# The first 32 tokens of a recurrent layer prepared ahead of the other 96 of their tile, with other places for setup and drain work

**Trace summary.** The page is one execution under the profiler, slowest core; times in us unless marked ns, Lnnn a source line. Parts: engine busy times, 40 slices in busy tenths (PEclk is TensorE's granted clock), DMA queues, the critical chain, the costliest instruction groups (busy, mean ns, idle before and its releaser), DMA issues.

```text
span 661.7 us, 21798 instructions
## 1 busy us (share of the span) xinstructions
PE 526.2 (80%) x7164; PEld 403.7 (61%) x7164; DVE 530.4 (80%) x3050; ACT 485.2 (73%) x3656; POOL 300.2 (45%) x535
## 2 busy tenths in 40 slices
PE   4677788888878888887888888888888888888673
PEld 3565666666666666665666666666666666666552
DVE  5556888888888888888888888888888888877877
ACT  3677777777777777777777777777777777777651
POOL 3433444544444455444444544445444444544333
PEclk9999999855555555555555655555555555555555
DMA  7000000000000000000000000000000000000000
GB/s 191 17 2 6 11 2 11 9 11 10 10 7 5 10 11 9 10 10 5 7 10 11 10 11 9 6 7 10 9 11 9 11 1 11 10 10 9 10 2 12
DMA packets 15174, 8.87 MB, mean 13 GB/s; under 512 B 1298, under 2 KB 14932, under 8 KB 15060
## 3 DMA queue, kind: packets, MB, share of 16 engines
q1 hardware_dynamic: 15060, 7.48, 4.0%
HBM read 3.41 MB, written 2.10 MB: 8 GB/s over the span
## 4 chain that ended last, share of the span: by engine, by line
PE 59%; ACT 33%; issue 4%; DVE 2%; POOL 1%; DMA 1%; SPq 0%; DVEq 0%; ACTq 0%
PE U L1066 15%; PE ZP L1070 13%; ACT guess L457 10%; PE DN L1066 8%; PE Z L1066 8%; ACT HF L446 7%; ACT h_near L447 6%; PE TA L1066 5%; PE TA L1176 5%; PE Z L1070 3%; PE DN L1176 2%; PE ZP L1066 1%; ACT xn_hi L462 1%; ACT pre_g L474 1%; ACT post_a_hi L462 1%
## 5 line engine op out<-in xcount | busy, mean ns | idle before, releaser
L1066 PEld LDWEIGHTS Z<-guess,wh_parts 128*128 128x128 bf16 x3069 | 162.7, 106 | 216.0 <-issue 178.9
L457 ACT ACTIVATE guess<-ZP 128x4 f16<-128x4 f32 x1023 | 176.9, 173 | 134.2 <-PE ZP L1070 132.3
L1070 PE MATMUL ZP<-h_near,wh_low 128*128 128x4 f16 x1023 | 168.1, 164 | 109.7 <-ACT h_near L447 104.3
L560 DVE TENSOR_TENSOR h_lo<-HF,guess 128x4 f16<-128x4 f32 x1024 | 164.9, 161 | 112.6 <-ACT HF L446 95.8
L1066 PE MATMUL Z<-guess,wh_parts 128*128 128x4 f16 x3069 | 227.4, 167 | 0.0
L447 ACT ACTIVATE h_near<-Z 128x4 f16<-128x4 f32 x1024 | 173.4, 169 | 0.0
L1070 PE MATMUL Z<-h_lo,wh_low 128*128 128x4 f16 x1023 | 167.8, 164 | 0.0
L446 ACT ACTIVATE HF<-Z 128x4 f32<-128x4 f32 x1024 | 161.8, 158 | 0.0
L1093 PEld LDWEIGHTS <-wh_low 128*128 128x128 f16 x1023 | 140.8, 138 | 7.8
L1105 PEld LDWEIGHTS <-wh_low 128*128 128x128 f16 x1023 | 106.6, 104 | 0.0
L356 POOL TENSOR_TENSOR pre_g_parts<-pre_g,pre_g_parts 128x256 f16<-128x256 f32 x62 | 43.6, 703 | 43.6 <-ACT pre_g L474 43.6
(11 more groups left out here) (277 smaller groups left out, 1278.3 us busy)
## 6 DMA issues: line engine op xcount, KB each, us to landing
result<-X SPq DMA_DIRECT2D x32, 64.0 KB, 1.5
emb_before<-emb SPq DMA_DIRECT2D x30, 62.0 KB
X<-x SPq DMA_DIRECT2D x3, 512.0 KB, 7.5
emb_before<-emb SPq DMA_DIRECT2D x30, 2.0 KB
X<-x SPq DMA_DIRECT2D x1, 448.0 KB, 4.9
w<-w_up_t SPq DMA_DIRECT2D x1, 256.0 KB, 2.7
w<-w_down_t SPq DMA_DIRECT2D x1, 256.0 KB, 3.4
wmats<-window_mats SPq DMA_DIRECT2D x1, 192.0 KB, 5.1
```

Source lines behind the costliest of these rows:

```text
L457: nc.scalar.activation(guess[par][:, cols], (Z[par] if first else ZP)[:, cols], ACT.Tanh).then_inc(guess_ready, 1)
L560: nc.vector.tensor_tensor(h_lo[par][:, cols], HF[:, cols], guess[par][:, cols], ALU.subtract).then_inc(hlo_ready, 1)
L1066: return nc.tensor.matmul(dst, stationary, moving, start=start, stop=stop, skip_group_check=True)
L1070: return nc.tensor.add_instruction(mybir.InstMatmult(name=nc.get_next_instruction_name(), start_tensor_calc=start, stop_tensor_calc=stop, ...
```

**Starting point.**

| what | us |
|---|---|
| time, median of 3 runs (663.34 to 663.68) | 663.56 |
| the profiled execution | 663.45 |
| its span in the trace | 661.7 |
| first guess of the recurrence starts | 16.09 |
| last guess starts | 637.33 |
| last write to X by VectorE ends, at about | 659.7 |
| busy PE / DVE / ACT / POOL | 526.2 / 530.4 / 485.2 / 300.2 |

**Reference program.**

```python
x = x + 0.5 * ternary_ffn(layernorm(x))     # ternary weights, gelu, a norm before each product
xi = einsum('btd,hd->bth', layernorm(x), Wi) + bi
h = tanh(xi[t] + h @ Wh.T + bh)             # a scan over 1024 steps
x = x + h
x = x + 0.5 * ternary_ffn(layernorm(x))
x = x + 0.5 * (layernorm(h2) * ln_g + ln_b) # of the mixture layer, what the kernel has to form
x = x + trajectories(layernorm(x))          # differences of tokens, softmax over 64 guides, 8-step window
x = x + 0.5 * (layernorm(...) * ln_g + ln_b)
```

**Patch.** In round -1 only the first 32 tokens (`FIRST`, 8 steps) go through transpose, split, input product and clamp; their sums lie in a free part of the bank Z[1]. The other 96 are transposed into U[0] and follow within steps 0 to 7 of round 0, and are added to ZP ahead of step 7. Weight preparation, the statistics of tile 1 and the sum of the biases stand at other places in the queues of ScalarE and VectorE. In the drain, the Gram products of the last tile have a bank of their own and stand ahead of four of the down products; ScalarE makes the copy x2; for the last tile the reciprocal length is one power on GpSimd, the product with the guides is one fp32 product instead of three of fp16 parts, and several places in the drain order differ. The diff is cut to its core.

```diff
+SOON = 8
+FIRST = SOON * BATCH
...
-            third_last_end = {1: 1, 3: 6.1, 4: 9.1, 5: 9.15, 6: 9.2, 7: 9.3, 8: 41.1, 9: 41.2, 10: 41.25}
+            third_last_end = {1: 1, 3: 6.1, 4: 9.1, 5: 9.15, 6: 9.2, 7: 9.3, 8: 40.4, 9: 41.15, 10: 41.2}
...
-            second_last_end = {0: 41.35, 1: 55.5, 3: 56.1, 4: 59.2, 5: 61.6, 6: 59.3, 7: 59.5, 8: 60.2, 9: 68.5,
+            second_last_end = {0: 41.45, 1: 57.2, 3: 57.3, 4: 59.2, 5: 61.6, 6: 59.35, 7: 59.5, 8: 59.6, 9: 68.5,
                                10: 68.6}
-            final = {19: 41.4, 17: 55.3, 18: 55.4}
+            final = {13: 41.1, 14: 41.2, 16: 43, 15: 43.45, 17: 55.05, 18: 55.1, 19: 41.4, 21: 49.5, 31: 59.1}
+            final_end = {1: 59.25, 2: 59.3}
...
+        def sums(r, par, k):
+
+            if r == 0 and k < SOON:
+                return Z[1][:, P + BATCH * k:P + BATCH * k + BATCH]
+            return Z[par][:, BATCH * k:BATCH * k + BATCH]
+
...
-                if k == 13 and traj:
+                if k == 14 and traj and is_last(r):
+                    root(irec[:], magc[:], p_mhalf[:], "magc", "irec", n_b)
...
                     nc.scalar.activation(wsign[:, 0, :], w32[:, 0, :], ACT.Sign).then_inc(S["sign"], 1)
+                if k == 3 and pre:
+                    high(F["pre"]["a_hi"][:], T_pre, "prexsT", "prea_hi", n_pre)
+                if k == 3 and r == -1:
                     act.wait_ge(S["in_down"], 16)
                     nc.scalar.activation(wtmp[:, 1, :], w32[:, 1, :], ACT.Abs,
                                          accum_out=absum[:, 1:2]).then_inc(S["abs_down"], 1)
-                if k == 3 and pre:
-                    high(F["pre"]["a_hi"][:], T_pre, "prexsT", "prea_hi", n_pre)
-                if k == 3 and r == -1:
...
                     high(F["post"]["a_hi"][:], post_T(r), "postxsT", "posta_hi", n_a)
+                if k == 9 and first and r == TILES:
...
                 if k == 11 and pre:
                     gelu_full("pre", n_pre, 1)
...
-                if k == 25 and pre:
-                    high(xn_hi[:], T, "xnT", "xnhi", n_pre)
+                if k == 25 and pre and r < 0:
+                    high(xn_hi[:, 0:FIRST], T[:, 0:FIRST], "xnT", "xnhi", 1)
+                if k == 0 and r == 0:
+                    high(xn_hi[:, FIRST:P], U[0][:, FIRST:P], "xnT", "xnhi", 2)
+                if k == 25 and pre and r >= 0:
+                    high(xn_hi[:], T, "xnT", "xnhi", n_pre + 1)
                 if k == 27 and traj and is_last(r):
-                    high(ex_hi[0:GUIDES, :], ZP[0:GUIDES, 0:P], "exT", "exhi", 1)
+                    high(ex32[:], ZP[0:GUIDES, 0:P], "exT", "exhi", 1)
...
                         low(fp["a_lo"][:], T_pre, fp["a_hi"][:], "prea_hi", "prea_lo", 1)
+                        up_weights(1)
+                    if k == 7:
+                        split_high()
                     if k == 9:
-                        thresholds(1)
-                        down_weights(0)
                         g_low("pre", 1, 0)
                     if k == 10:
+                        thresholds(1)
                         g_low("pre", 1, 1)
+                        down_weights(0)
+                    if k == 18:
                         down_weights(1)
-                    if k == 18:
-                        split_high()
+                        sum_biases()
+                    if k == 22:
                         split_rest(0)
-                    if k == 21:
+                    if k == 24:
+                        split_rest(1)
+                        split_rest(2)
+                    if k == 27:
                         dve.wait_ge(S["in_x1"], 16)
                         stats(fp["bn"], tile_of(1), "prebn")
-                        split_rest(1)
-                    if k == 22:
                         aggr_pair(fp, "premv", 0, 2)
-                        split_rest(2)
                         aggr_pair(fp, "premv", 1, 2)
-                    if k == 25:
+                if r == 0:
+                    if k == 0:
                         ffn_den("pre", 2)
                         ffn_scale("pre", 2)
-                    if k == 27:
+                    if k == 1:
                         normalise(fp["xs"][:], tile_of(1), fp["mv"][:, 0, 0:1], fp["scale"][:], "prescale", "prexs", 2)
-                if r == 0:
-                    if k == 1:
+                    if k == 2:
+                        low(xn_lo[:, FIRST:P], U[0][:, FIRST:P], xn_hi[:, FIRST:P], "xnhi", "xnlo", 2)
+                    if k == 5:
+                        clamped(xi16[:, FIRST:P], Z[0][:, FIRST:P], 2)
+                    if k == 4:
                         stats(fp["bn"], tile_of(2), "prebn")
-                    if k == 2:
+                    if k == 5:
                         aggr_pair(fp, "premv", 0, 3)
                         aggr_pair(fp, "premv", 1, 3)
...
+                    after(dve, "mag2", n_b)
+                    nc.vector.tensor_scalar(magc[:], mag2[:], MAG_EPS * MAG_EPS, None, ALU.max).then_inc(S["magc"], 1)
+                if k == 14 and traj and not is_last(r):
                     after(dve, "mag", n_b)
                     nc.vector.tensor_scalar(magc[:], mag[:], MAG_EPS, None, ALU.max).then_inc(S["magc"], 1)
-                if k == 14 and traj:
+                if k == 14 and traj and not is_last(r):
                     after(dve, "magc", n_b)
                     nc.vector.reciprocal(irec[:], magc[:]).then_inc(S["irec"], 1)
                 if k == (15 if is_last(r) else 14) and traj:
                     after(dve, "irec", n_b)
-                    nc.vector.tensor_scalar(imag[:], mag[:], MAG_EPS, irec[:], ALU.is_gt,
+                    length, least = (mag2, MAG_EPS * MAG_EPS) if is_last(r) else (mag, MAG_EPS)
+                    nc.vector.tensor_scalar(imag[:], length[:], least, irec[:], ALU.is_gt,
                                             ALU.mult).then_inc(S["imag"], 1)
                 if k == (17 if is_last(r) else 15) and traj:
...
+                        after(dve, "x2", r)
...
-                    if pre:
-                        after(dve, "xi", n_pre)
-                        nc.vector.tensor_scalar(xi16[:], Z[1 - par][:, 0:P], HALF_MAX, -HALF_MAX, ALU.min,
-                                                ALU.max).then_inc(S["xi16"], 1)
+                    if pre and r < 0:
+                        clamped(xi16[:, 0:FIRST], Z[1][:, P:P + FIRST], 1)
+                    if pre and r >= 0:
+                        clamped(xi16[:], Z[1 - par][:, 0:P], n_pre + 1)
...
                 dve.wait_ge(S["in_r"], 32)
                 nc.vector.tensor_scalar(wh_low[:], rw32[:, 1, :], HALF_MAX, -HALF_MAX, ALU.min,
...
+
+                dve.wait_ge(S["in_b1"], 32)
+                nc.vector.tensor_tensor(bias[:], rbias1[0:1, 0, :], rbias1[0:1, 1, :], ALU.add).then_inc(S["tern"], 1)
 
...
 
                 if r == 0:
                     pe.wait_ge(S["xi16"], 1)
...
             def ahead_step(r, par, k):
 
                 cols = slice(BATCH * k, BATCH * k + BATCH)
                 side, last = before(par, k)
...
@@ -1142,34 +1188,35 @@
                 def products(half, part, which):
                     for b in (2 * half, 2 * half + 1):
                         if which == "down":
-                            done = mm(d[:, 0:P], g[:, b, part, :], down_w[:, b * D:b * D + D], s == "pre" and b + part == 0, False)
+                            done = mm(d[:, 0:P], g[:, b, part, :], down_w[:, b * D:b * D + D], b + part == 0, False)
                         else:
                             done = mm(q[:, (1 + part) * P:(2 + part) * P], g[:, b, 0, :], g[:, b, part, :],
                                       b + part == 0, False)
                     return done
 
+                if s == "post":
+                    after(pe, "x2", TILES)
                 after(pe, s + "ghi", 1)
                 products(0, 0, "gram")
                 if s == "post":
                     products(0, 0, "down")
                 after(pe, s + "ghi", 2)
                 products(1, 0, "gram")
+                after(pe, s + "glo0", n)
+                products(0, 1, "gram")
                 if s == "post":
                     products(1, 0, "down")
-                else:
-                    pe.wait_ge(S["tern"], 3)
-                    products(0, 0, "down")
-                after(pe, s + "glo0", n)
-                products(0, 1, "gram")
-                products(0, 1, "down")
                 after(pe, s + "glo1", n)
-                if s == "post":
-                    products(1, 1, "down")
                 products(1, 1, "gram").then_inc(S[s + "gram"], 1)
                 if s == "pre":
                     pe.wait_ge(S["tern"], 4)
+                    products(0, 0, "down")
+                    products(0, 1, "down")
+                    pe.wait_ge(S["tern"], 5)
                     products(1, 0, "down")
-                    products(1, 1, "down").then_inc(S["down"], 1)
```

(133 more changed lines are left out.)

12 lines of the change are left out of this document (4 added, 8 removed).

**Predicted.** The serial recurrence's 621 us were to stand, so only setup and drain could move the time. Setup 1.6 us, minus 0.2 in the first steps, plus drain 0.95 made 2.35 us saved: 661.2 us, range 660.0 to 662.7.

**After the run.** About level: a run takes 0.18% less time than it did.

The changed kernel takes 662.16 us (median of 17 runs, 662.05 to 662.26) against 663.40 us (17 runs beside it), 1.24 us less: a ratio of 0.9982, with a 95% interval of 0.9975 to 0.9989. The profiled execution took 662.26 us, with a span of 660.4 us against 661.7 us.

What follows compares the result with a forecast made beforehand.

Steps and rivals of the forecast that it cites:

- The recurrence stands: Middle of the kernel: the serial recurrence at 0.607 us a step gains no operation in steady rounds, so its 621 us stand.
- the 0.2 charged: First eight steps: the other 96 tokens fill gaps and tile 1's statistics stand close to the clamp, costing 0.2 us.
- Absolute values of w_down behind the split of the activations: Setup, ScalarE: with the split placed first, the up products, the gelu and everything behind them start about 0.65 us earlier.
- Statistics of tile 1 and weight copies out of the way: Setup, between the feed-forward layer's end and its own statistics: this work comes later, taking off about 0.45 us.
- 32 columns instead of 128: Setup: transpose, split, five products and clamp work on fewer columns, estimated at 0.5 us for all of them.
- Four products behind the sum of squares: Drain: with four of the last tile's 16 products put behind it, the sum of squares starts about 0.4 us earlier.
- The reciprocal length out of a VectorE queue: Drain: the last tile's reciprocal length leaves a queue of VectorE work, for about 0.4 us.
- No low part of the exponentials: Drain: the low part of the exponentials, 0.15 us on the chain, goes away.
- the way to the other side: Setup: in-order queues catch on a wait placed too early, costing the setup's gain and about 1 us more, for 664.2 us.

**Why the prediction was right in the setup and wrong in the drain.**

The prediction was 661.2 us: no change in the recurrence, 1.6 us less in the setup, 0.2 us lost in the first steps, 0.95 us less in the drain. The kernel took 662.16 us, inside the range of 660.0 to 662.7, and faster as forecast, but the saving was 1.24 us and not 2.35, and 0.18% falls short of the 0.2% that was given a chance of 0.81. The range was wide enough to hold a drain whose sign was wrong.

**The main cause of the outcome.** The setup saves 1.74 us, and the drain, which was to save 0.95 us, costs 0.45 us in the trace: 22.81 us from the last guess to the last write to X, against 22.36. With the setup of before, the changed drain alone was 0.76 us slower than the kernel before (664.09 against 663.33 us), 0.44 us of it between the first and the last instruction. What turns the drain's gain into a loss is an order: the window products and the window scale of the last tile but one were moved behind the guides' product on TensorE and in front of v, the last tile's influence, on VectorE. v starts 0.95 us after its product is done, where before it started 0.04 us after. These two places alone, put into the kernel before, made it 0.95 us slower; put back in the changed kernel, they bring its drain from 22.81 to 22.32 us.

That is 0.49 us of the 1.40 us between the drain's forecast and its trace; even with the order put back the drain is only 0.04 us shorter than before. With the order put back, the guides' product starts 0.41 us later after the last guess (17.64 us against 17.23), because the window products now stand in front of it; the fp32 product itself takes 0.29 us more; and the savings ahead of it come to 0.72 us (17.95 to 17.23) where 0.95 was forecast. The four add up to 1.42 us.

**The recurrence stands.** Right: 621.24 us before, 621.32 us after. The work of the other 96 tokens in the first eight steps cost 0.12 us there, less than the 0.2 charged: the ninth guess starts 4.94 us after the first, before 4.82, and 4.83 in a kernel with 96 tokens ahead, where only 32 are left to follow.

**Absolute values of w_down behind the split of the activations (0.65 us).** Right in size: the split moved by 0.55 us (6.34 to 5.79), the first gelu by 0.63 (7.56 to 6.93), the sum of squares by 0.70 (9.91 to 9.21). Two more things moved with it: TensorE's sum of these absolute values, which stood in front of the up products (6.49 us), now stands behind them (7.28), and the up products wait for VectorE's up weights (done at 6.22) rather than for the split (6.07). No run separates them.

**Statistics of tile 1 and weight copies out of the way (0.45 us).** Right in kind, 0.1 us too large: between the start of the layer's output x and the start of its statistics lay 12.51 - 11.78 = 0.73 us, now 11.25 - 10.87 = 0.38, so 0.35 us. Two roots on GpSimd changed length beside it, that of the feed-forward layer by -0.20 us (0.93 to 0.73) and that of the layer norm by +0.13 (0.56 to 0.69); no term foresaw them, so part of the setup's close total is luck.

**32 columns instead of 128 (0.5 us).** Right: from xn to the first guess 2.40 us before (13.69 to 16.09) and 1.77 after. With 96 tokens ahead in place of 32 the same stretch took 2.14 us, so the columns themselves count. The splitting of the weights, which moved into this stretch, takes part of it: TensorE's products start at 13.68 us, right behind the last of it (13.40 + 0.20 us).

**Four products behind the sum of squares (0.4 us).** Mis-sized: counted from the last guess the sum of squares starts at 7.24 us instead of 7.45, which is 0.21 us. Four down products did go behind it, but two others, which had run before TensorE's wait for the low parts of the gelu, now stand behind that wait. So the stretch from there to the sum of squares lost two products net, 0.21 us in the chain of waits. emb, the normalised embedding further on, comes only 0.09 us earlier.

**The reciprocal length out of a VectorE queue (0.4 us).** The mechanism was right and the size too large: the length's inverse, imag, comes 0.34 us earlier (15.03 to 14.69 us after the last guess), 0.09 of it from the step before, so 0.25 us.

**No low part of the exponentials (0.15 us).** The step was wrong in what it left out. The product with the guides starts 0.72 us earlier, 0.38 of it from this step. But the one fp32 product that replaces three fp16 ones lasts 0.79 us against 0.50, so 0.29 us of the gain went into the product itself, and the wait that went away was the idle time in which TensorE had run the window products. At the product's end the drain was still 0.43 us ahead of before (18.02 against 18.45 us after the last guess).

**What failed.** The sum for the drain took only what the edits remove and did not follow the new places of the schedule to the engine that waits at them. The prediction named a queue caught on work placed too early as the way to the other side, but looked for it in the setup, and added it up wrongly: without the setup's 1.6 us and with 1 us more, 661.2 becomes 663.8 us and not 664.2. In the drain it was there for all to read: a number raised from 55.5 to 57.2 puts products behind the guides' product, and one raised from 56.1 to 57.3, still under the place of v, makes VectorE wait for them. From v to the end of the last write the new order changed little: 3.87 us before, 3.84 after, 0.25 us of the latter a wait for GpSimd's last root.

**What stays open.** The time outside the span from first to last instruction differs between the kernels: 1.73 to 1.74 us a run before, 1.82 with the change, 1.99 with the new setup and the old drain, 2.06 with the new drain and the old setup. It makes the setup alone look 0.2 us worse and the drain alone 0.3 us worse in time than in span, and no run shows its cause. No run puts the window products behind the guides' product and the window scale behind v, so whether the 0.43 us could be kept is not shown.

**What to carry to other kernels.**

Where queues run in order and places are set by hand, an edit that removes work must be read together with every place that moves: for each, ask what stands in front of it on its own engine and what its input now waits for. Two places of small operations in front of the last long chain cost 0.95 us in the kernel before, more than the 0.43 us that the savings ahead of them had brought in the changed one. An edit that removes a wait also removes the idle time in which other work ran: the window products, which had run while a product waited, then held it up by 0.41 us. To shorten the start of a serial stretch, prepare only what its first steps need and let the rest run in its gaps: the other 96 columns cost 0.12 us there.

**What was not expected of the hardware.**

Three fp16 products of 64 rows and 128 columns took 0.50 us together, the one fp32 product in their place 0.79 us, in two instructions in the trace (0.58 and 0.42 us). Both lengths are the same at either granted clock: 0.50 us at 0.50 in the kernel before and at 1.00 with the new setup alone, 0.79 us at 1.00 in the changed kernel and at 0.50 with the window places put back. The Trainium skill, in "FP8 and Floating Point Precision" under "TensorE Precision Notes", says that a true fp32 product takes four passes through the array. The direction agrees with this trace; four passes can't be counted in it, as it shows two instructions.

The same root of 128 values on GpSimd, pre_rms (the view of the tile in the kernel before gives least, median and longest in ns), takes 0.55 us in the median of its 32 uses, but its first use, in the setup, took 0.93 us before and 0.73 after; both times VectorE was working on weights in SBUF for at least part of it.

```profile
L362 POOL TENSOR_TENSOR pre_rms<-pre_ss,p_half x32: 537/547/931, 10.4 to 610.2; 128x1 f32<-128x1 f32 x32
```

The Trainium skill, in "GPSIMD Engine Reference" under "Specifications", says that the engine shares its SBUF interfaces with VectorE, with contention where VectorE's instruction is in a two-port mode or has two inputs in SBUF. The 0.93 us fits that, but not every case here does: the root of the layer norm, ln_r, took 0.69 us in the changed kernel beside two-input weight work, and 0.56 us in the kernel before, also beside two-input weight work. No run here separates the contention from other causes.

In the profile before, TensorE's granted clock fell to the lower level (1.2 GHz) in the eighth of the page's 40 slices, after five slices in which the engine was 70 to 89% busy, and stayed at or near it; in the profile after it stayed at 1.00 (2.4 GHz) throughout, at the same busy share. The recurrence took 621.24 us at a mean granted clock of 0.59 and 621.32 us at 1.00, and TensorE's busy time in it was 506.72 and 508.13 us: neither shows the clock. Nor does a single product: from 200 to 600 us the down products of the first feed-forward layer took 302 ns in the mean in both profiles, at granted clocks of 0.50 and 1.00.
